# Key copies of one unit issued by GpSimd, and half 1's feed-forward norm and tile order rearranged, in a decoder layer

## The chip, the cores and the metric

The kernel runs on one core of a Trainium2 chip. The metric is device time in microseconds (us) of one execution. Its engines are TensorE (PE, matmuls), VectorE (DVE), ScalarE (ACT), GpSimd (POOL) and SyncE (SP, which here only issues DMAs); they run side by side and meet only at semaphores.

## The reference

One pre-norm decoder layer over x of 8 batches, 112 tokens, 256 features, with a context of 375 tokens per batch:

```
x = x + self_attention(layernorm(x))         # 16 heads of 16, sparse mask, biases
x = x + cross_attention(layernorm(x), ctx)   # one head of 256, key mask
x = x + ffn(layernorm(x))                    # 256 -> 1024 gelu -> 256, ternary weights
```

The feed-forward block computes `gelu(x W1' + b1) W2' + b2`, where W1' and W2' are the weights rounded to -1, 0 or 1 by a threshold from their mean magnitude.

## The kernel before

The work is written out by hand in one program per engine; there is no scheduler. Each program's order is the order of its queue, and an instruction waits for the semaphores named ahead of it.

**Copies of queries and keys.** After the projections, ScalarE and GpSimd split each query and key block into three bf16 parts (`first_part`, `second_part`, `third_part`, signals `p1_ok`, `p2_ok`, `p3_ok`). DMAs then stack six 16-row copies of the parts on 96 partitions (`q_st`, `k_st`), so that one bf16 matmul sums the products of parts that matter. There are three units of stacks: unit 0 is batches 0 and 1, unit 1 is batches 2 and 3 (both of half 0), unit 2 is batches 4 to 7. A unit has 12 copies, six of queries and six of keys, of 112 KB each in units 0 and 1 and of 224 KB each in unit 2. SyncE issues all 36 in order in `stack`, then the load of w2 (`ffn_weights(1)`), then the context. They count on `qk_ld[unit]`.

**Attention slots.** TensorE goes through `a_slot(b)` for b = 0 to 7: scores of batch b, transposed scores and values of batch b - 1, output projection `project(b - 2)` of batch b - 2. It waits for a unit's copies at b = 0, 2 and 4. `project(0)`, in slot 2, also waits for `wol_ok`, the low part of the output weights, which GpSimd computes (`wout_l`, L428) after eight additions of a bias to x (L425), which follow the last `third_part`. The eight cross-attention slots come next.

**Feed-forward block.** Tokens are in two halves of 448 (`h`), features of the hidden layer in eight blocks (`f`). Per half and block TensorE makes four matmuls (`ffn_hidden`), ScalarE the gelu (`h_s`, L646), ScalarE or VectorE the rounded high part (`hh_s`, L658 or the cast L973), and VectorE or GpSimd the low part (`hl_s`, L967 or L454). The output has seven tiles of 128 tokens; a tile takes eight products with `hh_s` (`out_high`) and eight with `hl_s` (`out_low`). Tiles 0 to 2 need only half 0, tile 3 needs half 0's last tokens and half 1's first, so it counts as half 1. Then VectorE adds the residual (`ffn_out`, L978) and SyncE writes the tile out.

**The norm of half 1.** Its input are batches 4 to 7 after cross-attention; the last one is ready at the end of `cross_residual(7)` on VectorE. `spread` makes mean and variance, then an inverse root by a guess and three Newton steps. On VectorE (`root_guess`, `newton_step`) that is two instructions and nine, spread between its other work; on GpSimd (`inverse_root`) it is fourteen in a row. `ffn_norm` normalizes four batches, TensorE transposes them in `ffn_in(1)`, and ScalarE and VectorE bring both parts of the result back (`xh_t`, `xl_t`).

**Buffers.** `h_s` has four buffers, so gelu n waits for the low part n - 4. `ffn_in(1)` writes two banks of PSUM and waits for gelu 7.

Of the kernel before, what the change touches and what calls it, by code (L numbers as in the profile page):

```python
# [24 lines left out]
ALU = mybir.AluOpType  # L25
# [5 lines left out]
I32 = mybir.dt.int32  # L31
# [35 lines left out]
def build(nc, x, ctx_rows, ctx_cols, mask, w_qkv, b_qk, b_v, w_out, b_out, wq, wk, wv_t,  # L67
          w1_t, b1, w2_t, b2, eye, eye_b, band, select, late_mask, out):
    with ExitStack() as stack:
# [143 lines left out]
        st_ok, mv_ok, var_ok, root_ok, proot_ok, xn_ok = sems("st_ok mv_ok var_ok root_ok proot_ok xn_ok")  # L213
# [3 lines left out]
        qk_ld = sems("qk_ld0 qk_ld1 qk_ld2")  # L217
# [34 lines left out]

        def after(eng, signal, count):

            if count > 0:
                eng.wait_ge(signal, count)
# [25 lines left out]
        POOL_LOW = (2, 4)  # L282
        TOTALS = HB + 1
        DVE_ROOTS = ((2, 1),)
        POOL_ROOTS = ((1, 0), (1, 1), (2, 0))
# [6 lines left out]
        def _(sp):  # L292
# [47 lines left out]
            for of in qk_ld:  # L340
                sp.wait_ge(of, 32 * COPIES)
# [19 lines left out]
        def _(pool):  # L361
# [55 lines left out]
            for n in range(4, 8):  # L417
                third_part(n)
            pool.wait_ge(xnp_ok, 2 * KD)
# [19 lines left out]
            for of in qk_ld:  # L439
                pool.wait_ge(of, 32 * COPIES)  # L440
# [9 lines left out]
            for b in range(B):  # L450
                if b == B - 1:
                    for n in POOL_LOW:
                        wait_high(pool, n)
                        pool.tensor_tensor(hl_s[:, n, 0:HT], h_s[:, n % 4, :], hh_s[:, n, 0:HT].bitcast(F32),  # L454
                                           ALU.subtract).then_inc(hlp_ok, 1)
                if b == B - 1:
                    pool.wait_ge(x3p_ok, 2 * KD)
                pool.wait_ge(x2_ok, b + 1)
                pool.tensor_tensor(x_s[:, b, :], x1_s[:, b, :], b2_s[:], ALU.add).then_inc(xb2_ok, 1)  # L459
# [246 lines left out]
        def _(dve):  # L706
# [9 lines left out]
            def root_guess(n, h):  # L716

                spread(n, h)
                cols = slice(HB * h, HB * h + HB)
                first = 11 * DVE_ROOTS.index((n, h))  # L720
                v = var[:, n, cols]
                dve.wait_ge(mv_ok, HB * (HALVES * n + h + 1))
                dve.tensor_scalar(v, mv[:, n, cols, 1], EPS, None, ALU.add).then_inc(root_ok, 1)
                dve.wait_ge(root_ok, first + 1)
                dve.tensor_scalar(root[:, n, 0, cols].bitcast(I32), v.bitcast(I32), -0.5, float(MAGIC),
                                  ALU.mult, ALU.add).then_inc(root_ok, 1)

            def newton_step(n, h, i):
                cols = slice(HB * h, HB * h + HB)
                v, y, done = var[:, n, cols], root[:, n, i, cols], 11 * DVE_ROOTS.index((n, h)) + 2 + 3 * i  # L730
                dve.wait_ge(root_ok, done)
                dve.tensor_tensor(tmp[:, 0, cols], y, y, ALU.mult).then_inc(root_ok, 1)
                dve.wait_ge(root_ok, done + 1)
                dve.scalar_tensor_tensor(tmp[:, 1, cols], tmp[:, 0, cols], -0.5, v,
                                         ALU.mult, ALU.mult).then_inc(root_ok, 1)
                dve.wait_ge(root_ok, done + 2)
                dve.scalar_tensor_tensor(root[:, n, i + 1, cols], tmp[:, 1, cols], 1.5, y,
                                         ALU.add, ALU.mult).then_inc(root_ok, 1)

            def wait_root(n, h):  # L740

                if (n, h) in POOL_ROOTS:
                    dve.wait_ge(proot_ok, 14 * (POOL_ROOTS.index((n, h)) + 1))
                else:
                    dve.wait_ge(root_ok, 11 * (DVE_ROOTS.index((n, h)) + 1))

# [297 lines left out]
            root_guess(2, 1)  # L1044
            ffn_hidden(0, 3)
            newton_step(2, 1, 0)
# [3 lines left out]
            newton_step(2, 1, 1)  # L1050
            ffn_hidden(0, 7)
            newton_step(2, 1, 2)
# [5 lines left out]
            for f in range(FB):  # L1058
                if f == 2:
                    ffn_out(2)  # L1060
                if f == 0:
                    ffn_out(0)
                    ffn_out(1)
                if by_vector(FB + f):
                    ffn_high(1, f)
                ffn_hidden(1, f)
            for j in range(3, TILES):
                ffn_out(j)
# [3 lines left out]
        def _(pe):  # L1072
# [333 lines left out]
            for b in range(B):  # L1406
                if b in (0, 2, HB):
                    pe.wait_ge(qk_ld[b // 2], 32 * COPIES)
                if b == 1:
                    pe.wait_ge(ovz_ok, 1)  # L1410
                    pe.wait_ge(v_ok, B)
                a_slot(b)
# [54 lines left out]
            for j in range(2):  # L1467
                out_high(j, (FB - 1,))
                out_low(j, (FB - 2, FB - 1))
            out_high(2, range(FB))  # L1470
            ffn_in(1)
            out_low(2, range(FB))
            for f in range(FB):
                ffn_hidden(1, f)
            for j in range(3, TILES):
                ffn_out(j)
# [63 lines left out]
```

## Time and profile before

| | |
|---|---|
| Median of 3 runs | 151.34 us (151.28 to 151.59) |
| The profiled execution, its own time | 151.44 us |
| Its span in the profile | 149.6 us |
| Busy, share of the span | PE 96%, DVE 67%, ACT 54%, POOL 50% |
| Granted TensorE clock | 1.00 in every stretch read |
| DMA | 19.73 MB, mean 132 GB/s |

The span runs from the first instruction to the last; 1.84 us of the execution's own time lie outside it. The profile's busy shares are means over the whole span: what counts for a change is which wait ends last at the place where it is made. Idle time of an engine that nothing waits for costs nothing. A timeline row merges neighbouring instructions of one line, and its length then is that of them all. A landing time is counted from the issue of a DMA to its semaphore.

### The profile page before, as it was taken

To read this page: it belongs to the slowest core of one execution; us is meant where nothing else is said; L and a number is where in the kernel's file an instruction comes from. 1 tells how busy PE (TensorE), PEld (TensorE's weight loads), DVE (VectorE), ACT (ScalarE), POOL (GpSimd) and SP (SyncE) were. 2 spreads that over 40 slices of the span, in tenths; PEclk is the share of its full clock that TensorE was granted. 3 is DMA by queue.
4 is the path that set the end of the run, shared out by engine and by line. 5 is a ranking of instruction groups with operands and counts; after the bars stand their busy time and mean duration, and the time that the engine had idled before them with its cause. 6 is when DMAs were issued, how large, how long until landed. Compare 5 with 4: busy or idle time off the path is not lost.

```text
span 149.6 us, 3832 instructions
## 1 busy us (share of the span) xinstructions
PE 143.1 (96%) x1427; PEld 123.6 (83%) x1427; DVE 101.0 (67%) x257; ACT 80.4 (54%) x182; POOL 74.2 (50%) x111
## 2 busy tenths in 40 slices
PE   6999999989998999999999999999999999999893
PEld 2468989978896988988876988898879979989792
DVE  0469996875685886967852876567687478649721
ACT  0587898665554575455634424444348976259200
POOL 3307463899000008889999988995940133100000
PEclk9999999999999999999999999999999999999999
DMA  3999846677999997733333100000032100031022
GB/s 113 354 293 350 305 129 180 177 181 202 242 211 307 309 243 182 269 130 133 130 134 130 59 0 7 0 0 0 25 96 67 31 2 0 4 103 35 0 70 70
DMA packets 11882, 19.73 MB, mean 132 GB/s; under 512 B 1972, under 2 KB 8820, under 8 KB 11608
## 3 DMA queue, kind: packets, MB, share of 16 engines
q1 hardware_dynamic: 11128, 18.53, 41.6%
q10 hardware_dynamic: 704, 0.90, 2.1%
q8 instruction: 11, 0.18, 0.5%
q0 software_dynamic: 32, 0.07, 0.1%
q14 instruction: 7, 0.06, 0.1%
HBM read 12.15 MB, written 0.92 MB: 87 GB/s over the span
## 4 chain that ended last, share of the span: by engine, by line
PE 70%; SPq 12%; DMA 5%; DVE 4%; ACT 3%; issue 3%; POOL 1%; ACTq 0%; POOLq 0%
PE bank L1107 12%; SPq L323 12%; PE bank L1091 11%; PE bank L1375 7%; PE bank L1332 6%; PE bank L1183 5%; DMA k_st<-part_s 5%; PE bank L1142 5%; PE bank L1393 4%; PE bank L1386 4%; PE bank L1221 3%; PE bank L1210 3%; PE bank L1229 2%; PE bank L1321 2%; PE bank L1199 2%
## 5 line engine op out<-in xcount | busy, mean ns | idle before, releaser
L573 ACT ACTIVATE pt_s<-bank 112x448 f32<-112x448 f32 x32 | 16.5, 543 | 13.2 <-PE bank L1210 13.1
L870 DVE TENSOR_REDUCE nmax<-bank 112x4 f32<-112x448 f32 x32 | 18.4, 615 | 1.4 <-PE bank L1199 1.4
L708 DVE BATCH_NORM_STATS2 stats<-x_s 112x6 f32<-112x256 f32 x24 | 9.6, 422 | 6.2 <-DMA x_s<-x 5.6
L1183 PE MATMUL bank<-k_st,q_st 96*112 96x112 bf16 x128 | 11.9, 215 | 1.1 <-DMA k_st<-part_s 0.7
L370 POOL TENSOR_SCALAR low_s<-w_s,thr 128x512 f32<-128x512 f32 x8 | 12.6, 1578 | 0.2 <-POOL thr L438 0.2
L371 POOL TENSOR_SCALAR w_s<-w_s,thr 128x512 f32<-128x512 f32 x8 | 12.5, 1568 | 0.0
L1332 PE MATMUL bank<-p2t_s,ctx_r 125*128 125x112 f32 x96 | 12.0, 275 | 0.0
L1183 PE MATMUL bank<-q_st,k_st 96*112 96x112 bf16 x128 | 11.9, 215 | 0.0
L1210 PE MATMUL bank<-ms_s,sel_s 128*112 128x112 bf16 x128 | 11.8, 214 | 0.0
L409 POOL TENSOR_TENSOR part_s<-rest_s,part_s 128x448 bf16<-128x448 f32 x8 | 8.3, 1042 | 6.9 <-ACT part_s L480 6.9
L646 ACT ACTIVATE h_s<-bank,b_s 128x448 f32<-128x448 f32 x16 | 10.2, 639 | 2.7 <-PE bank L1375 2.6
L1091 PE MATMUL bank<-ctx_t,tt_s 128*112 128x375 f32 x32 | 11.5, 481 | 0.0
L459 POOL TENSOR_TENSOR x_s<-x_s,b_s 112x256 f32<-112x256 f32 x8 | 5.7, 736 | 11.6 <-DVE x_s L947 6.1
L1332 PEld LDWEIGHTS bank<-p2t_s,ctx_r 125*128 125x128 f32 x96 | 11.4, 192 | 0.0
L967 DVE TENSOR_TENSOR hl_s<-h_s,hh_s 128x448 fp32r<-128x448 f32 x14 | 8.5, 622 | 4.3 <-ACT hh_s L658 4.1
L1183 PEld LDWEIGHTS bank<-k_st,q_st 96*112 96x112 bf16 x128 | 10.1, 131 | 1.5 <-DMA k_st<-part_s 0.9
L1199 PE MATMUL bank<-band_s,eyeb_s 112*112 112x188 bf16 x64 | 10.6, 247 | 0.0
L373 POOL TENSOR_TENSOR w_r<-w_s,low_s 128x512 fp32r<-128x512 f32 x8 | 10.2, 1277 | 0.7
L1183 PEld LDWEIGHTS bank<-q_st,k_st 96*112 96x112 bf16 x128 | 9.9, 131 | 0.0
L1386 PE MATMUL bank<-w_r,hh_s 128*128 128x256 f32 x56 | 9.4, 289 | 0.4 <-ACT hh_s L658 0.3
L1375 PE MATMUL bank<-xh_t,w_r 128*128 128x448 f32 x32 | 9.7, 385 | 0.0
L435 POOL TENSOR_SCALAR thr<-thr 128x2 f32<-128x2 f32 x1 | 0.2, 250 | 19.1 <-DVE thr L844 19.1
(142 smaller groups left out, 376.0 us busy)
## 6 DMA issues: line engine op xcount, KB each, us to landing
ctx_t<-ctx_cols SPq DMA_DIRECT2D x4, 750.0 KB, 17.5
ctx_r<-ctx_rows SPq DMA_DIRECT2D x4, 750.0 KB
w_s<-w_t SPq DMA_DIRECT2D x2, 1024.0 KB, 9.8
q_st<-part_s SPq DMA_DIRECT2D x12, 112.0 KB, 2.5
k_st<-part_s SPq DMA_DIRECT2D x12, 112.0 KB, 2.3
q_st<-part_s SPq DMA_DIRECT2D x6, 224.0 KB, 4.2
k_st<-part_s SPq DMA_DIRECT2D x6, 224.0 KB, 5.8
x_s<-x SPq DMA_DIRECT2D x2, 448.0 KB, 6.5
```

The lines of the kernel that those rows point to most:

```text
L323: sp.dma_start(dst.rearrange("p h t -> p (h t)"), src.rearrange("p k t -> p (k t)")).then_inc(qk_ld[unit], 16)
L370: pool.tensor_scalar(low_s[:, c % 2, :], wf[:, sl], thr[:, 2, i:i + 1], None, ALU.is_lt).then_inc(low_ok, 1)
L573: act.activation(pt_s[:, g, :, :], banks[2 + g % 2][0:S, 0:GH * S].rearrange("p (h s) -> p h s", h=GH), ACT.Exp, scale=DH ** -0.5).then_in ...
L870: dve.tensor_reduce(nmax[:, b % 2, GH * g:GH * g + GH], banks[score_bank(b, g)][0:S, 0:GH * S].rearrange("p (h s) -> p h s", h=GH), AX.X, ...
L1091: mm = pe.matmul(out, lhs(k), rhs(k), start=(k == 0), stop=(k == KD - 1))
L1107: mm = pe.matmul(out, left[a](k), right[b](k), start=(i == 0 and k == 0), stop=(i == 2 and k == KD - 1))
L1183: pe.matmul(banks[bank][0:S, S * i:S * i + S], of_head(left, b, GH * g + i), of_head(right, b, GH * g + i), start=(i == 0), stop=False)
L1199: mm = pe.matmul(heads[:, :, a:a + EDGE], eyeb_s[0:S, 0:S], band_s[:, a:a + EDGE].unsqueeze(1).to_broadcast([S, GH, EDGE]), start=False, s ...
L1210: mm = pe.matmul(banks[2 + g % 2][0:S, S * i:S * i + S], sel_s[:, GH * g + i, :], ms_s[:, b % 2, :], start=False, stop=(i == GH - 1))
L1332: mm = pe.matmul(banks[YY][:, S * m:S * m + S], ctx_r[:, b * CC + c, P * m:P * m + P], p2t_s[:, c, :], start=(c == 0), stop=(c == CC - 1))
L1375: mm = pe.matmul(banks[HIDDEN_BANK[n]][:, 0:HT], w1_r[:, k, P * f:P * f + P], part[:, k, HT * h:HT * h + HT], start=(k == 0 and j == 0), s ...
L1386: pe.matmul(banks[OUT[j % 4]][:, 0:D], hh_s[:, f, P * j:P * j + P], w2_r[:, f, :], start=(f == 0), stop=False)
```

## The change

Two edits. First, unit 1's six key copies leave SyncE's program and stand in GpSimd's, behind the last `third_part` and ahead of the bias additions. They count on a semaphore of their own, and whoever waits for unit 1 waits for both.

Second, in the feed-forward block the eleven instructions of the inverse root of half 1 leave VectorE, and GpSimd's fourteen take their place, behind the low part of block 2. The low part of block 4 goes from GpSimd to VectorE. TensorE transposes half 1's rows (`ffn_in(1)`) ahead of tile 2's high products, and tile 2's low products move behind half 1's first layer, between products of tile 3. VectorE adds tile 2's residual last, with the others.

```
 (SyncE)
                 for side, j in ((0, 0), (0, 1), (1, 0), (0, 2), (1, 1), (1, 2)):
-                    stack(unit, side, j)
+                    if (unit, side) != (1, 1):
+                        stack(unit, side, j)
...
 (GpSimd)
             for n in range(4, 8):
                 third_part(n)
+            for c in range(COPIES):
+                pool.wait_ge((p1_ok, p2_ok, p3_ok)[K_PARTS[c]], 4)
+                pool.dma_start(k_st0[c:QK:COPIES, 1].rearrange("p h t -> p (h t)"),
+                               part0_s[:, 1, K_PARTS[c], 1].rearrange("p k t -> p (k t)")).then_inc(qk_pool, 16)
             pool.wait_ge(xnp_ok, 2 * KD)
...
                 if b == B - 1:
+                    inverse_root(2, 1)
                     pool.wait_ge(x3p_ok, 2 * KD)
...
-        POOL_LOW = (2, 4)
+        POOL_LOW = (2,)
...
 (VectorE)
-            root_guess(2, 1)
+            spread(2, 1)
             ffn_hidden(0, 3)
-            newton_step(2, 1, 0)
+            ffn_hidden(0, 4)
             ffn_high(0, 6)
             ffn_hidden(0, 5)
             ffn_hidden(0, 6)
-            newton_step(2, 1, 1)
             ffn_hidden(0, 7)
-            newton_step(2, 1, 2)
...
             for f in range(FB):
-                if f == 2:
-                    ffn_out(2)
...
-            for j in range(3, TILES):
+            for j in range(2, TILES):
                 ffn_out(j)
...
 (TensorE)
+            ffn_in(1)
             out_high(2, range(FB))
-            ffn_in(1)
-            out_low(2, range(FB))
             for f in range(FB):
                 ffn_hidden(1, f)
-            for j in range(3, TILES):
+            out_high(3, range(FB - 2))
+            out_low(2, range(FB))
+            out_high(3, (FB - 2,))
+            out_low(3, range(FB - 2))
+            out_high(3, (FB - 1,))
+            out_low(3, (FB - 2, FB - 1))
+            for j in range(4, TILES):
                 ffn_out(j)
```

GpSimd's queue after the projections, in the kernel before. `part_s` are the parts, `k_st` the stack of keys.

```order
L409 TENSOR_TENSOR part_s<-rest_s,part_s 128x448 [waits p2_ok] x4
L420 MEMSET ones_s 128x128 [waits xnp_ok]
L425 TENSOR_TENSOR x_s<-x_s,bout_s 112x256 [waits xna_ok,xn_ok,ld_c]
L425 TENSOR_TENSOR x_s<-x_s,bout_s 112x256 x7
L428 TENSOR_TENSOR wout_l<-wout_s,wout_h 128x512 [waits woh_ok]
```

The same place in the changed kernel's queue of GpSimd:

```order
L417 TENSOR_TENSOR part_s<-rest_s,part_s 128x448 [waits p2_ok] x4
L429 DMA k_st<-part_s 16x8x448 [waits p1_ok] x3
L429 DMA k_st<-part_s 16x8x448 [waits p2_ok] x2
L429 DMA k_st<-part_s 16x8x448 [waits p3_ok]
L432 MEMSET ones_s 128x128 [waits xnp_ok]
L437 TENSOR_TENSOR x_s<-x_s,bout_s 112x256 [waits xna_ok,xn_ok,ld_c]
L437 TENSOR_TENSOR x_s<-x_s,bout_s 112x256 x7
L440 TENSOR_TENSOR wout_l<-wout_s,wout_h 128x512 [waits woh_ok]
```

The six copies stand ahead of the additions of the bias and of `wout_l`, for which `project(0)` waits.

TensorE's queue from tile 1's last low products to half 1's first layer (`xh_t` with `w_r`), before. Products of `hh_s` are high, those of `hl_s` low, those of `xn_s` the transposes.

```order
L1393 MATMUL bank<-w_r,hl_s 128x256 [waits hl_ok] x2
L1386 MATMUL bank<-w_r,hh_s 128x256 [waits hh_ok] x6
L1386 MATMUL bank<-w_r,hh_s 128x256 [waits hho_ok]
L1386 MATMUL bank<-w_r,hh_s 128x256 [waits hh_ok]
L1085 MATMUL bank<-eye_s,xn_s 128x112 [waits xn_ok,h_ok]
L1085 MATMUL bank<-eye_s,xn_s 128x112 [waits xn_ok] x7
L1393 MATMUL bank<-w_r,hl_s 128x256 [waits hl_ok] x2
L1393 MATMUL bank<-w_r,hl_s 128x256 [waits hlp_ok]
L1393 MATMUL bank<-w_r,hl_s 128x256 [waits hl_ok]
L1393 MATMUL bank<-w_r,hl_s 128x256 [waits hlp_ok]
L1393 MATMUL bank<-w_r,hl_s 128x256 [waits hl_ok] x3
L1375 MATMUL bank<-xh_t,w_r 128x448 [waits x3h_ok,x3l_ok]
```

The same place on TensorE, changed:

```order
L1375 MATMUL bank<-w_r,hl_s 128x256 [waits hl_ok] x2
L1067 MATMUL bank<-eye_s,xn_s 128x112 [waits xn_ok,h_ok]
L1067 MATMUL bank<-eye_s,xn_s 128x112 [waits xn_ok] x7
L1368 MATMUL bank<-w_r,hh_s 128x256 [waits hh_ok] x6
L1368 MATMUL bank<-w_r,hh_s 128x256 [waits hho_ok]
L1368 MATMUL bank<-w_r,hh_s 128x256 [waits hh_ok]
L1357 MATMUL bank<-xh_t,w_r 128x448 [waits x3h_ok,x3l_ok]
```

The transposes now come ahead of tile 2's eight high products; its eight low ones are gone from here.

TensorE's queue just after half 1's first layer, before:

```order
L1386 MATMUL bank<-w_r,hh_s 128x256 [waits hh_ok]
L1386 MATMUL bank<-w_r,hh_s 128x256 [waits hho_ok]
L1386 MATMUL bank<-w_r,hh_s 128x256 [waits hh_ok]
L1393 MATMUL bank<-w_r,hl_s 128x256 [waits hl_ok] x6
L1386 MATMUL bank<-w_r,hh_s 128x256 [waits hho_ok]
L1393 MATMUL bank<-w_r,hl_s 128x256 [waits hl_ok] x2
```

TensorE's queue just after half 1's first layer, changed:

```order
L1368 MATMUL bank<-w_r,hh_s 128x256 [waits hh_ok]
L1368 MATMUL bank<-w_r,hh_s 128x256 [waits hho_ok]
L1375 MATMUL bank<-w_r,hl_s 128x256 [waits hl_ok] x2
L1375 MATMUL bank<-w_r,hl_s 128x256 [waits hlp_ok]
L1375 MATMUL bank<-w_r,hl_s 128x256 [waits hl_ok] x5
L1368 MATMUL bank<-w_r,hh_s 128x256 [waits hh_ok]
L1375 MATMUL bank<-w_r,hl_s 128x256 [waits hl_ok] x6
L1368 MATMUL bank<-w_r,hh_s 128x256 [waits hho_ok]
L1375 MATMUL bank<-w_r,hl_s 128x256 [waits hl_ok] x2
```

Tile 2's eight low products now stand behind the first six high ones of tile 3.

## Rows read from the trace of the kernel before

**Rows 1.** Chain that ended last: start us, us, what.
```profile
40.74 7.29 DMA k_st<-part_s
...
124.38 0.92 DVE hh_s L973
...
129.64 0.77 PE bank L1085 x8
...
131.36 6.82 PE bank L1375 x32
...
140.29 0.64 DVE hl_s L967
...
141.36 0.83 PE bank L1386 x7
...
143.25 0.83 PE bank L1386 x7
```

**Rows 2.** TensorE's timeline, two windows: start, us, engine, line, operation.
```profile
35.82 0.37 PE L1183 MATMUL bank<-k_st,q_st 96*112 96x112 bf16 x4
...
40.75 0.47 PE L1107 MATMUL bank<-wout_h,ot_h 128*112 128x256 f32 x2
...
48.06 0.41 PE L1183 MATMUL bank<-k_st,q_st 96*112 96x112 bf16 x4 [0.68 <-DMA k_st<-part_s]
...
124.33 2.23 PE L1386 MATMUL bank<-w_r,hh_s 128*128 128x256 f32 x14
```

**Rows 3.** SyncE's queue of copies, 18 to 62 us.
```profile
24.42 3.18 SPq L323 DMA_DIRECT2D q_st<-part_s  x5
...
30.22 1.89 SPq L323 DMA_DIRECT2D k_st<-part_s  x3
...
39.43 1.91 SPq L323 DMA_DIRECT2D k_st<-part_s  x3
```

**Rows 4.** DMA windows: issues, KB each, median us to landing.
```profile
k_st<-part_s SPq DMA_DIRECT2D x3, 112.0 KB, 2.3
...
wq_s<-wq SPq DMA_DIRECT2D x1, 256.0 KB, 5.5
...
eye_s<-eye POOLq DMA_DIRECT2D x1, 64.0 KB, 6.0
```

**Rows 5.** Busy time, PEclk, DMA share, GB/s of two windows.
```profile
24.40:32.15 7.75, 7.17 (x74) 6.67 (x73) 5.83 (x13) 5.27 (x11) 6.95 (x9) 1.00 0.67 179
36.80:48.00 11.20, 10.59 (x189) 9.37 (x187) 8.20 (x20) 5.94 (x14) 0.66 (x1) 1.00 1.07 247
```

**Rows 6.** GpSimd's timeline, three windows.
```profile
1.28 0.76 POOL L399 DMA_DIRECT2D eye_s<-eye  x1
...
29.47 5.53 POOL L425 TENSOR_TENSOR x_s<-x_s,bout_s 112x256 f32<-112x256 f32 x8
34.97 1.26 POOL L428 TENSOR_TENSOR wout_l<-wout_s,wout_h 128x512 fp32r<-128x512 f32 x1
...
103.34 0.19 POOL L393 TENSOR_SCALAR tmp<-tmp 112x4 f32<-112x4 f32 x1
103.62 0.20 POOL L395 TENSOR_TENSOR root<-tmp,root 112x4 f32<-112x4 f32 x1
...
121.16 1.16 POOL L454 TENSOR_TENSOR hl_s<-h_s,hh_s 128x448 fp32r<-128x448 f32 x1 [4.05 <-ACT hh_s L658]
123.89 1.16 POOL L454 TENSOR_TENSOR hl_s<-h_s,hh_s 128x448 fp32r<-128x448 f32 x1 [1.57 <-ACT hh_s L658]
```

**Rows 7.** VectorE beside two Newton chains.
```profile
103.42 0.35 DVE L926 TENSOR_SCALAR xr_s<-x_s,mv 112x256 f32<-112x256 f32 x1
...
121.89 0.38 DVE L714 BATCH_NORM_AGGREGATE mv<-stats 112x2 f32<-112x6 f32 x4
...
127.86 1.38 DVE L748 TENSOR_SCALAR xn_s<-x_s,mv,root 112x256 f32<-112x256 f32 x4
```

**Rows 8.** The cast of VectorE, L973: duration ns min/median/max, first and last start.
```profile
L973 DVE CAST hh_s<-h_s x5: 384/386/912, 124.4 to 139.9; 128x448 fp32r<-128x448 f32 x5
```

More of the change, by code:

```diff
@@ L212, in build @@
             "eps_ok away_ok dev_ok mid_ok set_ok begin_ok xna_ok wsa_ok")
-        st_ok, mv_ok, var_ok, root_ok, proot_ok, xn_ok = sems("st_ok mv_ok var_ok root_ok proot_ok xn_ok")
+        st_ok, mv_ok, var_ok, proot_ok, xn_ok = sems("st_ok mv_ok var_ok proot_ok xn_ok")
         wh_ok, wl_ok, xnl_ok = sems("wh_ok wl_ok xnl_ok")
@@ L216, in build @@
             "xnp_ok xnt_ok qkp_ok p1_ok r1_ok p2_ok p3_ok vp_ok v_ok xb_ok")
-        qk_ld = sems("qk_ld0 qk_ld1 qk_ld2")
+        qk_ld, qk_pool = sems("qk_ld0 qk_ld1 qk_ld2"), sem("qk_pool")
         wa_p, wa_ok, ws_ok, wsp_ok, thr_sum, thr_mean, thr_ok, low_ok, tern_ok = sems(
@@ L251, in wait_low, with wait_stacks @@
                 eng.wait_ge(hl_ok, n + 1 - sum(m < n for m in POOL_LOW))
+        def wait_stacks(eng, unit):
+            if unit == 1:
+                eng.wait_ge(qk_ld[unit], 16 * COPIES)
+                eng.wait_ge(qk_pool, 16 * COPIES)
+            else:
+                eng.wait_ge(qk_ld[unit], 32 * COPIES)
         def after(eng, signal, count):
@@ L280, in build @@
         VECTOR_HIGH = (6, 9, 11, 13, 15)
-        POOL_LOW = (2, 4)
+        POOL_LOW = (2,)
         TOTALS = HB + 1
-        DVE_ROOTS = ((2, 1),)
-        POOL_ROOTS = ((1, 0), (1, 1), (2, 0))
+        POOL_ROOTS = ((1, 0), (1, 1), (2, 0), (2, 1))
         OUT = (4, 0, 1, 3)
@@ L338, in ctx_rows_load @@
                 sp.dma_start(ctx_r[:, rows, :], ctx_rows[:, rows, :]).then_inc(ld_ctxr[c], 16)
-            for of in qk_ld:
-                sp.wait_ge(of, 32 * COPIES)
+            for unit in range(len(UNITS)):
+                wait_stacks(sp, unit)
             sp.wait_ge(vp_ok, B)
@@ L438, in _ @@
                 pool.tensor_scalar(thr[:, j, :], thr[:, 0, :], c, None, ALU.mult).then_inc(thr_ok, 1)
-            for of in qk_ld:
-                pool.wait_ge(of, 32 * COPIES)
+            for unit in range(len(UNITS)):
+                wait_stacks(pool, unit)
             pool.wait_ge(thr_ok, 2)
@@ L714, in spread @@
                     dve.bn_aggr(mv[:, n, b, :], stats[:, n, b, :]).then_inc(mv_ok, 1)
[L716 to L738, printed above, removed]
             def wait_root(n, h):
[L742 to L745, printed above, removed]
+                dve.wait_ge(proot_ok, 14 * (POOL_ROOTS.index((n, h)) + 1))
             def normalize(dst, n, b, signal):
@@ L1407, in _ @@
                 if b in (0, 2, HB):
-                    pe.wait_ge(qk_ld[b // 2], 32 * COPIES)
+                    wait_stacks(pe, b // 2)
                 if b == 1:
```

## The prediction

> **What bounds the kernel now.** I read the chain of waits first, then the timelines of the engines at the two places that the diff touches. The chain lies mostly on TensorE, at a granted clock of 1.00 in both windows of [rows 5]. So an edit can gain only where TensorE stands still, and the chain names two such places. The first is at 47.4 us: the last copy of unit 2 is issued at 40.74 and takes 7.29 us to land [rows 1], and TensorE, at the start of slot 4, waits 0.68 us for it [rows 2]. The second is the feed-forward block. From the first product of tile 0 at 124.33 [rows 2] to the first of tile 4 at 141.36 [rows 1] pass 17.0 us. The work between them: four tiles at 16 products each, where a tile without a wait takes 143.25 - 141.36 = 1.89 us (0.118 a product), so 7.6; eight transposes, 0.8; half 1's first layer, 6.8 [all rows 1]. That is 15.2 us, and 1.8 us are waits. From 124.33 to the transposes at 129.64 are 5.3 us for 40 products of 0.118, or 4.7: 0.6 us lost. After the first layer, from 138.2 to 141.36, one tile takes 3.2 us instead of 1.9: 1.3 us lost, until the low part of block 7, which VectorE finishes at 140.93.
>
> **Edit 1, what it removes.** SyncE issues copies one by one. From 24.42 to 41.34 it issues the 24 of units 1 and 2 in 16.9 us; three in a row take 1.9 us, so 0.64 each [rows 3]. Six less put unit 2 on the way 3.8 us sooner. That helps only if the DMA engines can carry it: from 36.8 to 48 they are full (share 1.07, 247 GB/s), but while the small copies of 112 KB go out the share is 0.67 [rows 5]. Using the idle third in 3.8 us brings 1.3 us of transfers forward, more than the 0.68 that is wanted. So I count the wait at slot 4 as gone: gain 0.68.
>
> **Edit 1, what it adds.** The trace has one DMA issued by GpSimd: it holds the engine for 0.76 us [rows 6]. Six take 4.6, with gaps some 4.7. They start where the bias additions stand now, at about 29.3, and the sixth starts at about 33.2. Two things wait behind that.
>
> (a) Slot 2 needs unit 1's keys. TensorE comes there at 35.82 [rows 2]. SyncE's last copy of the unit starts at about 31.5 now and lands 2.3 us later, 2 us ahead of time [rows 3, 4]. GpSimd's last one starts 1.7 us later. How long it takes to land no row shows. Lower bound: 2.3, as the same copy from SyncE [rows 4], landing at 35.5, no stall. Upper bound: 6.0, GpSimd's only DMA [rows 4], landing at 39.2, stall 3.4. That one ran in the kernel's first microseconds, where a load by SyncE, issued at the same time, took 5.5 too [rows 4]; so the start of the kernel explains nearly all of the 6.0, and the nearest row is the 2.3. I add 0.7 because unit 2's copies now run beside it: 3.0, landing at 36.2, stall 0.4.
>
> The Trainium skill ("DMA: Bandwidth & Descriptors", Anatomy of one DMA — SWDGE (gpsimd) path) gives a DMA from GpSimd about 2.0 us plus its bytes at 436 GB/s. That would be 2.3 us for 112 KB and no stall; the only row, 6.0 us for 64 KB, does not agree with it.
>
> (b) `wout_l` ends at 36.2 now and would end at 36.2 + 4.7 = 40.9. `project(0)` wants it at 40.75 [rows 2, 6]: 0.2 us, which lies inside the stall of (a), since that delays TensorE too. If (a) costs nothing, (b) costs its 0.2. The eight additions themselves are wanted from slot 3 on, after 41.5. Nothing else is near.
>
> Edit 1 is thus worth 0.68 - 0.4 = +0.3 us, between +0.5 and -2.7.
>
> **Edit 2, before half 1.** Part of the 0.6 us is a cast: VectorE's cast for block 6 takes 0.91 us from 124.38 [rows 1] where casts have a median of 0.386 [rows 8]. It overlaps GpSimd's low part of block 4, from 123.89 to 125.05 [rows 6]. That operation leaves GpSimd, so the cast takes 0.39 and TensorE, which needs block 6 at 124.33 + 6 x 0.118 = 125.0, doesn't wait for it. Tiles 0 and 1 then end at 124.33 + 32 x 0.118 = 128.1.
>
> Now the transposes come next, and they need the norm. The mean and variance are ready at 122.27 [rows 7], GpSimd is free at 122.32, and its chain of 14 goes at 0.28 us a step (103.34, 103.62) [rows 6]: 3.9 us, end at about 126.3. VectorE has lost eleven tiny instructions and gained one low part; it is free at about 126.6. Four normalizations take 1.38 [rows 7] and end at about 128.0. TensorE wants them at 128.1. It fits by 0.1 us, and every microsecond that the chain is late beyond that is a microsecond lost. The transposes (0.8) and tile 2's high products (0.95) follow; they hide the copies of the result to SBUF, which tile 2's low products hide now. The first layer starts at 128.1 + 0.8 + 0.95 = 129.9, where it started at 131.36: 0.95 of that is tile 2's low products, only moved, and 0.5 is real.
>
> **Edit 2, after the first layer.** Tile 3's last low product waits for VectorE, which is 140.93 - 131.36 = 9.6 us behind the first layer's start [rows 1]. That chain (gelu on ScalarE, then high and low parts) doesn't change; taking tile 2's residual out of it gives little, since ScalarE paces it. TensorE's own work up to that product is 6.8 + 15 x 0.118 = 8.6 us. With the eight moved products it is 9.5. So they cost nothing here: the chain still ends it. Tile 4 starts at 129.9 + 9.6 + 0.2 = 139.7 instead of 141.36. If this place were no longer idle, the move would be worth nothing. Edit 2 gives 1.7 us; its upper bound is the 1.8 us of waits, plus 0.2 for a wait inside the first layer's 6.8.
>
> **Sum.** 151.44 (the profiled execution's own time, span 149.6) - 0.3 - 1.7 = 149.4. The median of the runs is 0.1 lower, well inside this.
>
> **Rivals.**
>
> A, slower: the copies from GpSimd land as late as its only one did. TensorE stands at slot 2 until 39.2, 3.4 us. Edit 1 then costs 2.7, and 151.44 + 2.7 - 1.7 = 152.4. The point from which it decides: a stall of 0.68 + 1.7 = 2.4 us, or 5.0 us from issue to landing. For it speaks the only row of such a DMA, against it the load of SyncE that was as slow beside it. Chance 0.18.
>
> B, in between: they take about 4.3 us, since unit 2's copies of twice the size now fill the DMA engines from about 28.3 on. Stall 1.7, edit 1 costs 1.0, and 150.7. Chance 0.15.
>
> C, edit 2 is lost to the port: GpSimd's chain now runs beside five low parts of VectorE, which read two tiles of SBUF. If each holds it for 0.5 us, the chain ends 2.0 to 2.5 us later (five by 0.5 less what falls into gaps), the transposes start 2 us late, and edit 2 gives nothing or loses 0.3. With edit 1 that is 151.3. For it: the cast that GpSimd held for 0.5 us. Against it: GpSimd's steps at 103.34 and 103.62 keep their 0.28 though VectorE's 0.35 us operation from SBUF to SBUF covers the second one [rows 6, 7]. Chance 0.12.
>
> The Trainium skill ("SBUF — State Buffer", Who interferes with whom) has this as a rule: VectorE with two SBUF inputs, or in its two-port mode, keeps out a GpSimd instruction that reads SBUF, and the reverse. By that rule, 151.3 is what to expect. The cast agrees with it, the steps at 103.34 do not.
>
> D, edit 1 doesn't do what it says: unit 2 lands no sooner because the DMA engines stay full, and the wait at slot 4 remains. As TensorE arrives there 0.4 later and the landing is at 48.0 as before, edit 1 gives 0, and 149.7. Chance 0.05.
>
> **Numbers.** The forecast, 149.4, has the other 0.50; its own range is 148.9 (no stall, all waits of edit 2 gone) to 149.9. Range for 8 in 10: from 148.8 to 151.3; it leaves out A and a little more. A change of 0.2%, 0.3 us, is about what these runs can tell from none. Faster: forecast, B, D and a sliver of C, 0.72. Within 0.2%: half of C and the border of A, 0.08. Slower: most of A and the rest of C, 0.20.
>
> **What would show it.** After the change: no wait of TensorE for `k_st` at slot 4; one of 0.4 us at slot 2, whose length is the verdict on A and B; six DMA issues on GpSimd near 0.76 us; no cast near 0.9 us in half 0; GpSimd's chain in 3.9 us; the transposes at about 128.1 less what edit 1 gained, without a wait; eight low products between 6 high ones and the rest of tile 3, and a wait of at most 0.2 us before its last. I would be wrong if DMA issues of GpSimd took over 1 us each (`wout_l` would then hold `project(0)` for 1.6 us), or if the chain on GpSimd stretched.

## The result: the changed kernel is 3.2% slower, and the profile after

| | Median | Runs | Ratio to before, 95% interval |
|---|---|---|---|
| Before | 151.47 us | 151.28 to 152.05 (4) | |
| After | 156.58 us | 155.95 to 156.93 (4) | 1.032 (1.029 to 1.036) |

The forecast was 149.4 us. Some executions of some of these kernels are a few per cent longer than the rest; every ratio here compares the others alone. The profiled execution of the changed kernel took 156.57 us, its span is 154.7, so 5.1 us more than before in both.

TensorE's timeline in the changed kernel at slots 2 and 4, and at the feed-forward block (start us, us, engine, line, operation; in brackets the idle time before it and what ended it):

```profile
40.00 0.59 PE L1165 MATMUL bank<-k_st,q_st 96*112 96x112 bf16 x4 [4.05 <-issue]
...
53.41 0.37 PE L1165 MATMUL bank<-k_st,q_st 96*112 96x112 bf16 x4
...
133.96 1.58 PE L1067 MATMUL bank<-eye_s,xn_s 112*128 112x112 f32 x8 [0.34 <-DVE xn_s L734]
...
136.43 0.67 PE L1357 MATMUL bank<-xh_t,w_r 128*128 128x448 f32 x2
...
146.32 0.99 PE L1368 MATMUL bank<-w_r,hh_s 128*128 128x256 f32 x7
```

Beside [rows 2]: slot 2 began at 35.82 and begins at 40.00, after an idle time of 4.05 us. Its first group of four then takes 0.59 us where it took 0.37. At slot 4 the wait of 0.68 is gone.

The windows of the changed kernel around slot 2 (PE, PEld, DVE, ACT, POOL busy, PEclk, DMA share, GB/s):

```profile
32.00:36.00 4.00, 3.83 (x79) 3.11 (x76) 2.16 (x4) 2.12 (x6) 4.00 (x7) 1.00 1.04 253
36.00:38.00 2.00, 0.00 (x0) 0.00 (x0) 0.26 (x1) 0.65 (x2) 2.00 (x4) 0.88 1.08 199
38.00:40.00 2.00, 0.00 (x0) 0.03 (x1) 0.00 (x0) 0.00 (x0) 2.00 (x3) 0.50 1.04 207
40.00:42.00 2.00, 2.00 (x19) 2.00 (x20) 0.98 (x2) 0.00 (x0) 0.58 (x1) 0.50 1.08 212
42.00:44.00 2.00, 2.00 (x19) 2.00 (x18) 0.28 (x2) 1.09 (x2) 0.00 (x0) 0.50 1.09 225
44.00:46.00 2.00, 2.00 (x34) 1.86 (x36) 1.83 (x4) 0.75 (x2) 0.00 (x0) 0.92 1.11 265
46.00:48.00 2.00, 2.00 (x44) 1.64 (x42) 0.75 (x4) 1.24 (x4) 0.00 (x0) 1.00 0.88 318
```

While TensorE stood still its granted clock fell to 0.50, the lower of its two levels (1.2 GHz). It stayed there from 40 to 44, when TensorE was busy all the time again: 19 matmuls in 2 us where 44, in part smaller ones, fit between 46 and 48. And the DMA engines are full from 32 to 46.

**The account.** Every shift against the kernel before can be read from the starts of the same group in both. At slot 2 it is 40.00 - 35.82 = 4.18 us. TensorE would have come to slot 4 at 48.06 - 0.68 = 47.38 before, and comes at 53.41: a shift of 6.03, so slots 2 and 3 took 1.85 us longer at the low clock. As nothing waits there any more, 0.68 come back: 5.35. For the feed-forward block I take as its start the last `x_s` of cross-attention on VectorE, and as its end the first product of tile 4 (in the timeline, where it stands at 141.19 before). The first is shifted by 126.21 - 120.91 = 5.30, the second by 146.32 - 141.19 = 5.13. So edit 1 costs 5.3 us, and edit 2 gives 0.17.

The rows of the kernel before for this (VectorE's last `x_s`, TensorE's start of half 1's first layer and of tile 4), and the last `x_s` in the changed kernel:

```profile
120.91 0.48 DVE L947 SCALAR_TENSOR_TENSOR x_s<-bank,rec_s,x_s 112x256 f32<-112x256 f32 x1 [0.58 <-PE bank L1107]
...
131.31 0.67 PE L1375 MATMUL bank<-xh_t,w_r 128*128 128x448 f32 x2
...
141.19 0.99 PE L1386 MATMUL bank<-w_r,hh_s 128*128 128x256 f32 x7
```

```profile
126.21 0.48 DVE L933 SCALAR_TENSOR_TENSOR x_s<-bank,rec_s,x_s 112x256 f32<-112x256 f32 x1 [0.58 <-PE bank L1089]
```

The landing times of the key copies that GpSimd issues and of SyncE's for unit 2 (issues, KB each, median us to landing):

```profile
k_st<-part_s SPq DMA_DIRECT2D x6, 224.0 KB, 7.9
...
k_st<-part_s POOLq DMA_DIRECT2D x6, 112.0 KB, 4.8
```

The issues of GpSimd's six by themselves: ns min/median/max, first and last start, and their landing times:

```profile
L429 POOL DMA_DIRECT2D k_st<-part_s x6: 532/533/579, 29.3 to 32.0; - x6
...
DMA to landing us min/median/max: 3.5/4.8/8.0
```

The issues are cheaper than thought, 0.53 us each. The landing is the trouble: 3.5 us at best, 8.0 at worst. The sixth is issued at 32.0, and 32.0 + 8.0 = 40.0 is the start of slot 2. `wout_l` had ended at 39.4 and held nothing up.

GpSimd's chain and VectorE beside it in the changed kernel, two timelines:

```profile
128.28 0.56 POOL L397 TENSOR_TENSOR tmp<-root 112x4 f32<-112x4 f32 x1
128.92 0.20 POOL L399 TENSOR_TENSOR tmp<-tmp,var 112x4 f32<-112x4 f32 x1
129.21 0.62 POOL L401 TENSOR_SCALAR tmp<-tmp 112x4 f32<-112x4 f32 x1
129.91 0.23 POOL L403 TENSOR_TENSOR root<-tmp,root 112x4 f32<-112x4 f32 x1
130.22 0.61 POOL L397 TENSOR_TENSOR tmp<-root 112x4 f32<-112x4 f32 x1
130.90 0.46 POOL L399 TENSOR_TENSOR tmp<-tmp,var 112x4 f32<-112x4 f32 x1
131.45 0.51 POOL L401 TENSOR_SCALAR tmp<-tmp 112x4 f32<-112x4 f32 x1
...
133.16 0.20 POOL L403 TENSOR_TENSOR root<-tmp,root 112x4 f32<-112x4 f32 x1
```

```profile
128.16 0.63 DVE L953 TENSOR_TENSOR hl_s<-h_s,hh_s 128x448 fp32r<-128x448 f32 x1 [0.59 <-ACT hh_s L671]
129.15 0.63 DVE L953 TENSOR_TENSOR hl_s<-h_s,hh_s 128x448 fp32r<-128x448 f32 x1 [0.37 <-ACT hh_s L671]
129.69 0.39 DVE L959 CAST hh_s<-h_s 128x448 fp32r<-128x448 f32 x1
130.14 1.76 DVE L953 TENSOR_TENSOR hl_s<-h_s,hh_s 128x448 fp32r<-128x448 f32 x3
133.40 1.38 DVE L734 TENSOR_SCALAR xn_s<-x_s,mv,root 112x256 f32<-112x256 f32 x4 [1.49 <-POOL root L403]
```

Five steps of GpSimd take 0.46 to 0.62 us instead of 0.20, and each falls under a low part of VectorE: 128.28 + 0.56 = 128.84 is just behind the low part's end at 128.79, 129.21 + 0.62 = 129.83 just behind 129.78. The chain takes 133.36 - 127.70 = 5.7 us instead of 3.9. VectorE waits 1.49 us for it.

### The profile page after: what moved, and what is told of

It is laid out like the page before. It is cut to its first block, busy times and chain, and to the rows that moved or that the text cites. A ratio compares the mean times of both kernels' runs of the same rounds, so it can differ in the third digit from the quotient of the medians.

```text
span 154.7 us, 3835 instructions
## 1 busy us (share of the span) xinstructions
PE 145.0 (94%) x1427; PEld 125.7 (81%) x1427; DVE 99.9 (65%) x247; ACT 80.5 (52%) x182; POOL 80.9 (52%) x130
## 4 chain that ended last, share of the span: by engine, by line
PE 74%; DVE 9%; issue 7%; POOL 5%; ACT 3%; DVEq 0%; POOLq 0%; ACTq 0%
PE bank L1073 11%; PE bank L1165 9%; PE bank L1089 9%; PE bank L1357 7%; PE bank L1314 6%; PE bank L1203 5%; PE bank L1124 5%; PE bank L1192 4%; PE bank L1181 3%; PE bank L1368 3%; PE bank L1375 3%; PE bank L1211 3%; PE bank L1067 2%; PE bank L1303 2%; POOL part_s L417 1%
## 5 line engine op out<-in xcount | busy, mean ns | idle before, releaser
L1165 PE MATMUL bank<-k_st,q_st 96*112 96x112 bf16 x128 | 12.5, 223 | 4.5 <-issue 4.5
L1165 PEld LDWEIGHTS bank<-k_st,q_st 96*112 96x112 bf16 x128 | 10.8, 138 | 4.8 <-issue 4.8
L953 DVE TENSOR_TENSOR hl_s<-h_s,hh_s 128x448 fp32r<-128x448 f32 x15 | 9.3, 625 | 5.3 <-ACT hh_s L671 4.9
L1192 PE MATMUL bank<-ms_s,sel_s 128*112 128x112 bf16 x128 | 12.3, 220 | 0.0
L1073 PE MATMUL bank<-ctx_t,tt_s 128*112 128x375 f32 x32 | 11.5, 481 | 0.0
L1181 PE MATMUL bank<-band_s,eyeb_s 112*112 112x188 bf16 x64 | 11.1, 257 | 0.0
L1165 PEld LDWEIGHTS bank<-q_st,k_st 96*112 96x112 bf16 x128 | 10.4, 136 | 0.0
L1192 PEld LDWEIGHTS bank<-ms_s,sel_s 128*112 128x112 bf16 x128 | 9.6, 136 | 0.0
```

The costliest lines, as they stand in the source:

```text
L1073: mm = pe.matmul(out, lhs(k), rhs(k), start=(k == 0), stop=(k == KD - 1))
L1165: pe.matmul(banks[bank][0:S, S * i:S * i + S], of_head(left, b, GH * g + i), of_head(right, b, GH * g + i), start=(i == 0), stop=False)
L1181: mm = pe.matmul(heads[:, :, a:a + EDGE], eyeb_s[0:S, 0:S], band_s[:, a:a + EDGE].unsqueeze(1).to_broadcast([S, GH, EDGE]), start=False, s ...
L1192: mm = pe.matmul(banks[2 + g % 2][0:S, S * i:S * i + S], sel_s[:, GH * g + i, :], ms_s[:, b % 2, :], start=False, stop=(i == GH - 1))
```

## The experiments

The theory after this reading has three parts. Edit 1 loses because the copies of unit 1 (GpSimd's) and of unit 2 (SyncE's, sooner and twice as large) share the same DMA engines, and the stall that follows also takes TensorE's clock. Edit 2 gives nothing because VectorE's low parts hold up GpSimd's chain. The order of TensorE in edit 2 is sound by itself. The rivals: a DMA issued by GpSimd is slow whatever runs beside it; the clock has a cause other than the stall; the order is what fails.

Kernels measured together share one chip and its runs of the kernel before: median 151.77 us for the first two sets, 151.65 for the third. All ratios are against those. The feed-forward block is compared by the distance from the last `x_s` to tile 4, as above: 20.28 us before, 20.11 after. What happened earlier in the kernel drops out of it.

### Each edit alone

Edit 1 alone, the diff's parts for SyncE and GpSimd:

```
+                    if (unit, side) != (1, 1):
...
+            for c in range(COPIES):
+                pool.wait_ge((p1_ok, p2_ok, p3_ok)[K_PARTS[c]], 4)
+                pool.dma_start(k_st0[...], part0_s[...]).then_inc(qk_pool, 16)
```

> Only edit 1: GpSimd issues unit 1's key copies, the feed-forward block is as before. Theory: the whole loss comes from here, as TensorE waits 4.05 us at slot 2 and then runs on the halved clock until 44.1 us, about 2 us more, less the 0.68 us of slot 4; so 156.4 to 157.0 us, with a wait of about 4 us at slot 2 and a window of clock 0.5. Rival: edit 2 makes part of the loss; then this stays under 155.5.

Measured: 156.54 us, ratio 1.032 (1.027 to 1.037), as slow as both edits together. Slot 2 waits 3.3 us where about 4 were expected, and from 40 to 44 the clock was 0.61 and 0.54. The distance to tile 4 is 20.29, as before. The whole loss is edit 1's. Its parts differ somewhat from those above: the start of slot 2 is 3.5 us later than before, the slots 2 and 3 take 1.4 us longer, and 0.88 us go in a wait of TensorE at 60.4 that the changed kernel doesn't have and that no run explains.

Edit 2 alone, the parts for VectorE, GpSimd and TensorE:

```
+                    inverse_root(2, 1)
-            root_guess(2, 1)
+            spread(2, 1)
+            ffn_in(1)
             out_high(2, range(FB))
```

> Only edit 2: Newton chain of half 1 on GpSimd, block 4's low part on VectorE, and the new order of tile 2's products; copies as before. Theory: the chain is stretched by VectorE's low parts (5.7 us instead of 3.9), which eats the gain of the order; 151.0 to 151.4 us. Rival, my forecast's sum: 149.6 to 149.8.

Measured: 151.65 us, ratio 0.998 (0.996 to 1.001), 0.25 us above the range expected and not to be told from no change. The distance is 20.10. The chain on GpSimd takes the same 5.7 us as in the changed kernel, with the same five slow steps.

### Edit 2: the port or the order

The same order of TensorE, block 4's low part on VectorE, but the Newton chain left there:

```
-                    inverse_root(2, 1)
-            spread(2, 1)
+            root_guess(2, 1)
...
+            newton_step(2, 1, 0)
+            ffn_hidden(0, 4)
```

> Edit 2 without its Newton part: the order of tile 2's products and block 4's low part on VectorE as in the changed kernel, but the inverse root stays in eleven small instructions on VectorE. Theory (port): the normalized rows end at about 129.3 us, the transposes are through at 129.9, tile 4 starts at 140.6 instead of 141.4, and the time is 150.5 to 150.8 us, faster than only edit 2. Rival (the order itself gives nothing): 151.1 to 151.5.

Measured: 150.75 us, ratio 0.992 (0.989 to 0.995). The distance is 19.45, which is 0.83 less than before. Without its Newton part the rest of edit 2 is worth something. VectorE and TensorE, two timelines of this kernel:

```profile
127.29 1.38 DVE L748 TENSOR_SCALAR xn_s<-x_s,mv,root 112x256 f32<-112x256 f32 x4
```

```profile
127.94 1.48 PE L1084 MATMUL bank<-eye_s,xn_s 112*128 112x112 f32 x8
```

The normalizations begin at 127.29, straight behind the last Newton step. In the kernel with edit 2 alone they begin at 128.36, and its last `x_s` is 0.48 later. Counted from the last `x_s`, the normalizations thus begin 0.6 us sooner with the chain on VectorE, although VectorE then has eleven instructions more to do.

Now the port by itself, which is the name here for the path to SBUF that VectorE and GpSimd may have to share. The kernel with edit 2 alone, but VectorE's low parts of blocks 3 to 7 read a bank of PSUM as their first input. It leaves out the true low parts of these blocks, so its output is not the layer's; it is there for its timing:

```
+                source = banks[YY][:, 0:HT] if 3 <= n < FB else h_s[:, n % 4, :]
-                dve.tensor_tensor(hl_s[:, f, toks], h_s[:, n % 4, :], hh_s[:, f, toks].bitcast(F32),
+                dve.tensor_tensor(hl_s[:, f, toks], source, hh_s[:, f, toks].bitcast(F32),
```

> Only edit 2, with VectorE's low parts of blocks 3 to 7 of half 0 reading an unused bank of PSUM in place of h_s; their values are thereby other ones, their number, size and length the same. They now have one input in SBUF. Theory (port): GpSimd's chain takes 3.9 us again, the transposes start without a wait, and the time is 149.6 to 150.0 us (1.0 to 1.2% under before). Rival (the chain is slow for another reason): as only edit 2, 151.2 to 151.7.

Measured: 150.58 us, ratio 0.993 (0.991 to 0.996). The same places as above, in the timelines of GpSimd, VectorE and TensorE of this kernel:

```profile
123.38 0.20 POOL L389 TENSOR_TENSOR tmp<-root 112x4 f32<-112x4 f32 x1
...
126.47 0.20 POOL L395 TENSOR_TENSOR root<-tmp,root 112x4 f32<-112x4 f32 x1
```

```profile
123.26 0.62 DVE L969 TENSOR_TENSOR hl_s<-bank,hh_s 128x448 fp32r<-128x448 f32 x1 [0.58 <-ACT hh_s L659]
...
126.92 1.37 DVE L749 TENSOR_SCALAR xn_s<-x_s,mv,root 112x256 f32<-112x256 f32 x4
```

```profile
128.56 0.93 PE L1083 MATMUL bank<-eye_s,xn_s 112*128 112x112 f32 x8
...
130.39 0.68 PE L1373 MATMUL bank<-xh_t,w_r 128*128 128x448 f32 x2
...
140.29 0.99 PE L1384 MATMUL bank<-w_r,hh_s 128*128 128x256 f32 x7
```

VectorE's low parts take the same 0.62 us at the same places, but the five slow steps of GpSimd are back at 0.20, and the chain takes 126.67 - 122.80 = 3.9 us. The only thing that changed is where VectorE's first input lies. So the mechanism is shown: a low part of VectorE with both inputs in SBUF holds up GpSimd's small steps, which read SBUF. The distance is 18.96, which is 1.32 less than before; that is what edit 2 would have given without it. The median came down by 1.2 us or 0.7%, less than the 1.0 to 1.2% that were expected, and the time lies between the ranges of the theory and of the rival. The profile shows why the medians say less than the block: TensorE waited 1.22 us at slot 4 for unit 2's copies here, 0.68 in the kernel before. In the eight profiles of kernels without edit 1 this wait lies anywhere between 0.29 and 1.22 us, so a few tenths between two medians are not yet the edit's.

The Trainium skill ("SBUF — State Buffer", Who interferes with whom) says just this: VectorE contends with a GpSimd instruction that reads SBUF when both of its own inputs are in SBUF, and does not, outside its two-port modes, when at most one is. The trace agrees, 0.56 and 0.62 us against 0.20.

### Edit 1: who is late, the issuer or the engines

GpSimd issues at the same time, but SyncE holds the copies of unit 2 back until GpSimd's have landed:

```
+                    if (unit, side, j) == (2, 0, 0):
+                        sp.wait_ge(qk_pool, 16 * COPIES)
```

> Only edit 1, and SyncE holds unit 2's copies back until GpSimd's six have landed, so that nothing of its own runs beside them. Theory (they land late because they share the DMA engines): median landing at most 3.6 us and the last before 35.8, so no wait at slot 2, and a longer one at slot 4, since unit 2 starts at about 35: 48 plus 1 to 3 us. Rival (a copy from GpSimd is slow by itself): median landing 4.5 us or more, and slot 2 waits over 1 us.

Measured, in one execution: 156.8 us. The landing times of GpSimd's copies in this kernel:

```profile
DMA to landing us min/median/max: 2.2/2.5/2.9
```

Two windows of this kernel, while they land and around slot 4, and TensorE's timeline:

```profile
32.00:34.00 2.00, 2.00 (x38) 1.96 (x37) 1.57 (x3) 1.22 (x4) 2.00 (x4) 1.00 0.67 191
...
48.00:54.00 6.00, 3.32 (x30) 3.32 (x31) 1.57 (x3) 0.70 (x2) 0.00 (x0) 0.69 0.85 260
```

```profile
35.83 0.37 PE L1198 MATMUL bank<-k_st,q_st 96*112 96x112 bf16 x4
...
50.68 0.62 PE L1198 MATMUL bank<-k_st,q_st 96*112 96x112 bf16 x4 [3.28 <-DMA k_st<-part_s]
```

With the DMA engines nearly to themselves (share 0.67 from 32 to 34, 1.00 in the changed kernel) the same six copies, issued at the same times, land in 2.5 us instead of 4.8 and 2.9 at most instead of 8.0, and slot 2 starts at 35.83 without a wait. So GpSimd as the issuer is not slow, and the rival is out. Nor can VectorE's work beside the copies be the cause: from 28 to 35 us it is the same in both kernels. The price is paid at slot 4, where unit 2 is now 3.28 us late; and the clock falls there too.

Next, GpSimd's copies ahead of the third parts of half 1 instead of behind them, while the DMA engines seem to have room:

```
-            for n in range(4, 8):
-                third_part(n)
             for c in range(COPIES):
                 ...
+            for n in range(4, 8):
+                third_part(n)
```

> Only edit 1, with GpSimd's six copies ahead of half 1's third parts instead of behind them (about 22 us, when their sources are ready). Theory (they came too late and beside unit 2's copies of twice the size): they land before 30 us, slot 2 doesn't wait, slot 4's 0.68 us are gone: 150.6 to 150.9 us. Rival (GpSimd's copies land late whatever surrounds them, or half 1's third parts come late and hold unit 2): slot 2 or slot 4 waits 0.5 us or more, 151.3 or above.

Measured: 155.22 us, ratio 1.010 (1.007 to 1.014). The twelve executions lie between 152.5 and 156.5 us, so the ratio is the least that this version costs. A gain had been expected; the rival's number came. The chain of waits, and TensorE's timeline:

```profile
23.75 4.94 DMA k_st<-part_s
```

```profile
28.93 0.38 PE L1196 MATMUL bank<-k_st,q_st 96*112 96x112 bf16 x4 [1.63 <-DMA k_st<-part_s]
```

GpSimd's copies now ran beside the last ones of unit 0, and took the time from those: the last key copy of unit 0 takes 4.94 us to land, where SyncE's copies of this size take 2.3 [rows 4], and slot 0 waits 1.63. The clock then was 0.60 from 30 to 32 and 0.54 from 32 to 34. The wait at slot 4 was gone, as in the changed kernel. So whoever issues earlier than before takes from the unit that is due next.

What does the clock cost? The changed kernel with 18 products of zeros ahead of the wait at slot 2, into a bank that is free:

```
+                    if b == 2:
+                        keep_warm(18, AO)
                     wait_stacks(pe, b // 2)
```

> The changed kernel with 18 products of zeros on TensorE (into a bank that nothing uses then, some 3.4 us) ahead of its wait at slot 2, so that it isn't idle while it waits; the result doesn't change. Theory: the stall stays (slot 2 starts at about 40.0), but the clock stays at 1.0, and the 2 us that slot 2 lost on the halved clock come back: 154.3 to 154.8 us. Rival (the clock costs nothing beyond the stall, or falls anyway): 156.3 to 156.8.

Measured: 154.64 us, ratio 1.023 (1.017 to 1.029), faster than the changed kernel by 1.9 us in the medians, which come from two chips (by 0.9% or 1.4 us in the ratios, whose intervals lie close together but apart), and by 2.1 in the spans (152.6 and 154.7). TensorE's timeline, then one of the windows:

```profile
35.74 3.57 PE L1124 MATMUL bank<-x_s 112*128 112x448 bf16 x18
39.41 0.38 PE L1165 MATMUL bank<-k_st,q_st 96*112 96x112 bf16 x4
...
50.84 0.37 PE L1165 MATMUL bank<-k_st,q_st 96*112 96x112 bf16 x4
```

```profile
40.00:42.00 2.00, 2.00 (x36) 2.00 (x34) 1.48 (x4) 0.98 (x2) 0.55 (x1) 1.00 1.09 213
```

The clock stays at 1.00, and from slot 2 to slot 4 pass 50.84 - 39.41 = 11.43 us, against 53.41 - 40.00 = 13.41 in the changed kernel. The copies were nearly as late (slot 2 starts 0.6 us sooner). So the clock is 2.0 us of the loss, and its cause is that TensorE had nothing to do.

### Looking for more

Three variants of the version with the order alone, and that version once more. First, w2's load behind SyncE's wait for unit 2, so that it doesn't share the DMA engines with it:

```
-            ffn_weights(1)
...
+            ffn_weights(1)
             sp.wait_ge(vp_ok, B)
```

> The kernel with the new order and Newton steps on VectorE (e3_order), and the load of w2 issued behind the wait for unit 2's copies instead of ahead of it. Theory: w2 shares the DMA engines with unit 2's last copies; without it they land at least 0.7 us sooner and slot 4 doesn't wait: 0.6 us less than e3_order, 150.0 us. Rival: w2 now lands too late for the sums of its magnitudes (wanted at about 52 us), and the thresholds and slot 5 wait: 150.8 or more.

Measured: 151.29 us, ratio 0.995 (0.993 to 0.998), no better than the order alone, which is the rival's number. Whether unit 2 landed sooner can't be told: slot 4 started at 47.91, and at 47.93 and 48.66 in the two profiles of the order alone. In the profiled execution a new wait of 2.60 us appeared in TensorE's timeline:

```profile
56.19 0.49 PE L1106 MATMUL bank<-wout_h,ot_l 128*112 128x256 f32 x2 [2.60 <-DVE ot_l L850]
```

VectorE was then held by the sum over w2, which waited 2.65 us for the load. That execution took 153.14 us, 1.85 above the median, so the length of the wait isn't to be taken as typical.

Second, the normalizations ahead of the low parts of blocks 6 and 7:

```
-            ffn_hidden(0, 6)
...
             ffn_norm(7)
+            ffn_hidden(0, 6)
+            ffn_hidden(0, 7)
```

> As the kernel with the new order and Newton steps on VectorE (e3_order), but VectorE makes the last two steps and the four normalizations ahead of the low parts of blocks 6 and 7, and TensorE transposes half 1's rows ahead of the products of tiles 0 and 1 that need these. Theory (what is left there is TensorE's wait for the normalized rows, 0.6 us): the first layer starts 0.2 to 0.5 us sooner; 150.0 to 150.6, and not above e3_order. Rival: the low parts of blocks 6 and 7 come late instead, and the products of tiles 0 and 1 wait for them by as much: as e3_order, 150.75.

Measured: 151.15 us, ratio 0.998 (0.995 to 1.000), so the rival's outcome and no gain. The distance is 19.46: the normalizations start 5.64 us behind the last `x_s` instead of 6.58, but the tiles' last low products now wait for the two low parts instead, and tile 4 starts where it did.

Third, block 4's low part back on GpSimd:

```
-        POOL_LOW = (2,)
+        POOL_LOW = (2, 4)
-            ffn_hidden(0, 4)
```

> As e3_order, but block 4's low part stays on GpSimd. Theory (port, the other way round): the cast of block 6 again takes 0.91 us instead of 0.39, and TensorE waits 0.3 us for it, but VectorE has 0.5 us less to do and its normalized rows are not later; so within 0.3 us of e3_order. Rival: moving that low part was a good part of the gain: 151.2 or more.

Measured: 151.33 us, ratio 0.999 (0.996 to 1.001), distance 19.71. The time is the rival's; the distance, 0.2 to 0.3 us longer than with the order alone, says that moving this low part is about a third of the 0.83. VectorE's timeline shows the cast as slow as in [rows 8]:

```profile
124.90 0.91 DVE L973 CAST hh_s<-h_s 128x448 fp32r<-128x448 f32 x1 [0.44 <-ACT h_s L646]
```

> e3_order once more beside these two, since it is what they are read against: 150.3 to 151.0 us, 0.7 to 1.0% under before.

Measured: 150.98 us, ratio 0.996 (0.994 to 0.998), distance 19.52; in the ratio less than the 0.7 to 1.0% expected. With the first measurement this is the best version of the study that computes the layer: faster than the kernel before by 0.4 to 0.8% and than the changed one by about 3.6% (150.75 and 150.98 against 156.58, on different chips). It takes of the change only TensorE's order and the move of block 4's low part. The two distances, 19.45 and 19.52, differ by 0.07 us, the spans of the two profiles by 0.8: 0.39 of it at slot 4, where TensorE waited 0.55 us in one and 0.94 in the other, and 0.33 ahead of 31 us.

## Why the prediction was wrong, by its steps

**Edit 1, what it removes: gain 0.68.** The wait at slot 4 did go, but in the changed kernel it says nothing about the copies, as TensorE came only at 53.41. The forecast was that 3.8 us of earlier issuing bring 1.3 us of transfers forward. SyncE's first context load waits for the unit's landing. It started at 48.17 before and at 47.84 after, so 0.3 us sooner: had TensorE come at 47.38, it would still have waited about 0.4 us. But this landing varies. The load started at 47.65 with edit 1 alone and at 46.90 in the kernel with products of zeros, and between 48.03 and 48.76 in six other profiles of kernels that have neither edit 1 nor a moved load of w2. The gain is thus 0.2 to 1.9 us, and whether the whole 0.68 would have gone is open. What failed for certain is the issuing. SyncE needed 15.3 us (24.41 to 39.75) for the 18 copies that 0.64 us each would have put out in 11.5. I put that down to the full DMA engines (share 1.00 to 1.08 from 30 to 38), as every part was ready by 29.4; no run tests it:

```profile
24.41 7.14 SPq L330 DMA_DIRECT2D q_st<-part_s  x11
31.59 4.36 SPq L330 DMA_DIRECT2D k_st<-part_s  x3
```

Three copies in 4.36 us, where [rows 3] has three in 1.9. Rival D had the full DMA engines and was given 0.05.

**Edit 1, (a): a landing of 3.0 us, stall 0.4.** This is the step that failed. The last copy took 8.0 us, the median one 4.8, and the stall was 4.05. Even the upper bound, 6.0, was too low. It was set aside as a matter of the kernel's start, but there was a crowd then too: the DMA engines' share was 1.00 to 1.05 from 4 to 7 us. The price of 2.3 us was that of the same copy beside small ones; "I add 0.7 because unit 2's copies now run beside it" saw the right cause and gave it no number from the trace. The trace had one: unit 2's own last copy took 7.29 us [rows 1] in just such a crowd. The kernel with SyncE held back shows both sides: a median of 2.5 us nearly alone, and 4.8 together (5.3 and 5.8 in the two other kernels with the same copies). Rival A named the right place and nearly the right stall (3.4), at 0.18.

**A term that was missing: the clock.** No part of the sum and no rival held the 1.85 us that TensorE lost after the stall at the clock of 0.50. Even rival A, with its stall of 3.4, came out at 152.4 for lack of it: with a stall of 4.05 and 1.85 for the clock its own sum is 151.44 + 4.05 + 1.85 - 0.68 - 1.7 = 155.0. The missing 1.5 to the 156.57 are edit 2's.

**Edit 1, (b): the issues and `wout_l`.** The issues took 0.53 us each instead of 0.76, and `wout_l` ended at 39.4 instead of 40.9. That cost nothing, as forecast.

**Edit 2, before half 1: 0.5 us.** The cast takes 0.39 as forecast. The chain "in 3.9 us" took 5.7, because of five low parts beside it. This is rival C: 0.5 us were supposed for each low part, and the steps grew by 0.26 to 0.42. It had 0.12. The evidence against it was misread. At 103.42 a `TENSOR_SCALAR` of VectorE, with one large input, ran beside GpSimd's steps [rows 6, 7], and they kept their 0.28. But the rule in question speaks of two inputs, which is what the low parts have. And it ended at 103.77, when the step from 103.62 to 103.82 was nearly over by itself: even a step held until then would have looked the same. A counterexample has to be of the kind that is in dispute, and long enough to show.

**Edit 2, after the first layer: the moved products are free.** This held. From the start of the first layer to tile 4 pass 9.89 us (136.43 to 146.32), with eight products more than in the 9.88 before (131.31 to 141.19). In the changed kernel the eight low products lie where TensorE stood before, and the wait before the last pair is 0.2 us (two products in 0.41, 0.23 without a wait):

```profile
144.18 0.95 PE bank L1375 x8
...
146.07 0.41 PE bank L1375 x2
```

In all, the block gained 0.17 us instead of 1.7. Without the port it gains 1.32. Half of the other 0.35 was never there: the forecast reckoned tile 4's start from the timeline's 124.33 and took it from the chain's 141.36, where the timeline has 141.19, so the 1.7 and the "1.8 us of waits" are both 0.17 too large. The rest is small differences spread over the block. In that kernel the first layer starts 9.06 us behind the last `x_s`, where 8.99 were forecast (129.9 - 120.91), and takes 9.90 to tile 4 (130.39 to 140.29), where 9.8 were.

## What to carry to other kernels

Before a transfer is moved to another queue, read what the DMA engines carry at that time, and price the landing by the slowest one in the crowd that it joins, not by the fastest row of the same size. A stall of TensorE of some microseconds can cost half as much again, since the clock falls with it (4.05 us and 1.85 here); price both. A small chain on GpSimd that reads SBUF is cheap only where VectorE doesn't run instructions with two inputs in SBUF (3.9 us against 5.7). And take both ends of a difference from one view of the profile.

## What the runs showed of the hardware

**Issuers share the DMA engines, and a crowd is slower for everybody.** Six copies of 112 KB issued by GpSimd landed in 2.5 us (median) nearly alone and in 4.8 beside SyncE's of 224 KB; beside unit 0's they made those slow, 4.94 us. Copies between SBUF and SBUF of this kind filled the engines at 200 to 265 GB/s. The Trainium skill ("DMA: Bandwidth & Descriptors", Issuing engines are not separate DMA queues) says that DMAs started by different engines interleave on the same 16, and that more issuers save only the time of issuing. The runs agree as far as they go: with six copies less, SyncE's last issue ended 1.6 us sooner (39.75 instead of 41.34) and unit 2 landed 0.3 us sooner.

**The clock follows idleness, and is slow to come back.** After waits of 4.05, 3.3 and 3.28 us the clock was at or near 0.50 for some 4, 3 and 6 us although TensorE was busy again (until 44, 44 and 57 us). It fell within the wait in the changed kernel (0.75 from 37 to 38) and behind it with edit 1 alone (1.00 until 40, 0.72 from 40 to 41, after a wait that ended at 39.3). After 3.57 us of products of zeros in the place of the wait it was 1.00 throughout. The length of a wait alone doesn't decide: one of 1.63 us at slot 0 was followed by 0.60 and 0.54, one of 2.60 us near 55 us by 1.00. The executions of the kernel with the early copies lie 4 us apart; the two at a mean clock of 1.000 took 152.5 and 152.8 us, the other ten, at 0.998 or less, from 153.8 to 156.5. Whether the clock makes the whole difference isn't shown.

**Which instructions hold each other up depends on the pair.** VectorE's low part (two SBUF inputs) made GpSimd's tiny steps wait until its end. GpSimd's low part made VectorE's cast take 0.91 us instead of 0.39. A step at 128.92 between two low parts took 0.20. Whether VectorE's cast holds GpSimd's steps isn't shown: the cast ended at 130.08 and the step from 129.91 at 130.14, which is where it would have ended either way.
